# Gather stage of a cross-attention and product-key expert kernel: two engines' programs from straight code to a loop of two tiles, and nine groups of row slots to eight

**Profile.** The page is one execution under the profiler, slowest core; times in us unless marked ns, Lnnn a source line. Parts: engine busy times, 40 slices in busy tenths (PEclk is TensorE's granted clock), DMA queues, the critical chain, the costliest instruction groups (busy, mean ns, idle before and its releaser), DMA issues.

```text
span 3235.7 us, 36477 instructions
## 1 busy us (share of the span) xinstructions
PE 2861.9 (88%) x10310; PEld 1364.6 (42%) x10310; DVE 2406.9 (74%) x5220; ACT 1820.4 (56%) x5589; POOL 2139.9 (66%) x2224
## 2 busy tenths in 40 slices
PE   8999999898888888888888888888888888888877
PEld 6777766333333333333333333333333333333322
DVE  5888715887777777777777777777777777777765
ACT  3566502666565565656565565556565556565554
POOL 1555513677777777777777677777777777777773
PEclk9999999999999999999999999999999999999999
DMA  6222103999999999999999999999999999999996
GB/s 223 82 70 75 38 30 143 387 412 412 412 412 411 412 413 412 411 412 412 412 411 412 410 411 410 404 412 403 412 407 412 406 407 412 406 409 410 403 411 250
DMA packets 324864, 1133.10 MB, mean 350 GB/s; under 512 B 36331, under 2 KB 36971, under 8 KB 324024
## 3 DMA queue, kind: packets, MB, share of 16 engines
q0 software_dynamic: 294912, 1073.87, 83.0%
q1 hardware_dynamic: 29088, 56.41, 4.9%
q10 hardware_dynamic: 664, 0.50, 0.1%
HBM read 1113.87 MB, written 16.78 MB: 349 GB/s over the span
## 4 chain that ended last, share of the span: by engine, by line
DMA 43%; PE 16%; POOL 12%; issue 11%; DVE 4%; ACT 0%; POOLq 0%; DVEq 0%; ACTq 0%
DMA rows<-in_table,expert_idx 39%; PE banks L1327 11%; POOL rows L785 11%; DMA expert_more_rows<-in_table,expert_idx 4%; PE banks L1306 2%; POOL expert_more_rows L785 1%; DVE expert_diag L980 1%; PE banks L1241 1%; DVE expert_top_i L889 1%; DVE rows L966 1%; PE banks L1253 0%; DVE expert_top_s L881 0%; DVE expert_coef L972 0%; PE banks L1282 0%; DVE banks L858 0%
## 5 line engine op out<-in xcount | busy, mean ns | idle before, releaser
L785 POOL DMA_INDIRECT rows<-in_table,expert_idx x1824 | 1723.5, 945 | 670.6 <-issue 561.1
L1327 PE MATMUL banks<-rows,expert_diag 128*128 128x512 f32 x3648 | 1711.7, 614 | 311.4 <-DVE expert_diag L980 311.0
L1150 ACT ACTIVATE rows<-rows 128x512 f32<-128x512 f32 x1824 | 1124.2, 617 | 950.6 <-DVE rows L966 950.6
L966 DVE TENSOR_TENSOR rows<-rows,banks 128x2048 f32<-128x2048 f32 x456 | 1042.8, 2287 | 547.4 <-DMA rows<-in_table,expert_idx 545.8
L1327 PEld LDWEIGHTS banks<-rows,expert_diag 128*128 128x128 f32 x3648 | 680.0, 194 | 1299.5 <-issue 730.3
L1306 PE MATMUL banks<-amat,expert_xnT 128*128 128x512 f32 x992 | 465.2, 592 | 2.0 <-ACT banks L1141 1.3
L980 DVE TENSOR_TENSOR expert_diag<-banks,expert_coef 128x512 f32<-128x512 f32 x512 | 347.2, 678 | 0.7
L1150 ACT ACTIVATION_READ_ACCUMULATOR rows<-rows 128x1 f32 x1824 | 339.9, 186 | 0.0
L1306 PEld LDWEIGHTS banks<-amat,expert_xnT 128*128 128x128 f32 x992 | 188.3, 190 | 238.7 <-issue 229.1
L785 POOL DMA_INDIRECT expert_more_rows<-in_table,expert_idx x224 | 212.8, 950 | 81.5 <-issue 73.7
L1327 PE MATMUL banks<-expert_more_rows,expert_diag 128*128 128x512 f32 x448 | 208.7, 609 | 37.5 <-DVE expert_diag L980 37.3
(11 more groups left out here) (125 smaller groups left out, 2085.5 us busy)
## 6 DMA issues: line engine op xcount, KB each, us to landing
rows<-in_table,expert_idx POOLq DMA_INDIRECT x1824, 10.5
attention_xT_t<-in_x_T SPq DMA_DIRECT2D x32, 256.0 KB, 3.0
attention_x_t<-in_x SPq DMA_DIRECT2D x32, 256.0 KB, 3.0
x_dram<-rows SPq DMA_DIRECT2D x32, 256.0 KB, 2.0
expert_x_t<-x_dram SPq DMA_DIRECT2D x32, 256.0 KB, 6.1
out_y<-expert_x_t SPq DMA_DIRECT2D x32, 256.0 KB, 6.1
rows<-in_w_q SPq DMA_DIRECT2D x4, 1024.0 KB, 6.5
rows<-in_w_qT SPq DMA_DIRECT2D x4, 1024.0 KB, 8.7
```

The source lines that it names most:

```text
L785: pool.indirect_dma_start(four(n)[:, k, :], None, table[:, :], bass.IndirectOffsetOnAxis(ap=idx[:, t % 2, at:at + 1], axis=0))\
L966: return dve.tensor_tensor(down, down, xn_ps[:, par, :].unsqueeze(1).to_broadcast([P, HALF, D]), ALU.mult)
L1150: ins = act.activation(down, down, ACT.Copy, accum_out=hid[:, j % RING, k:k + 1])
L1327: mm = pe.matmul(out_ps[:, par, :], diag[:, j % RING, k, :], four(t * HALVES + j)[:, k, D:2 * D], start=(j == 0 and k == 0), stop=(j == HA ...
```

**Timings so far.**

| what | value |
|---|---|
| median of three runs | 3235.7 us |
| the profiled execution: its own time, its span | 3237.84 us, 3235.7 us |
| busy share of the span: PE, DVE, ACT, POOL | 88%, 74%, 56%, 66% |
| granted TensorE clock | 0.984 |
| queue of the indirect DMAs | 294912 packets, 1073.87 MB, 83.0% of 16 engines' span |
| HBM traffic over the span | 349 GB/s |

**Reference program.**

```python
x = x + xattn(layernorm(x), ctx, ctx, mask, wq, bq, wk, bk, wv, bv, wo, bo)   # 16 heads, 77 context tokens
x = x + ffn(layernorm(x), w_q, bn_gamma, bn_beta, keys, down_embed, up_embed)

def ffn(x, ...):                       # H = 8 heads, 128 x 128 experts, 8 picked by each head
    q = batchnorm(x @ w_q)             # over all tokens
    sim = einsum('pbnhd,hkpd->pbnhk', q, keys)
    sx, ix = top_k(sim[0], 8); sy, iy = top_k(sim[1], 8)
    scores, pk = top_k(sx[..., :, None] + sy[..., None, :], 8)       # of the 64 pairs
    indices = (ix * 128 + iy) at pk
    wd, wu = down_embed[indices], up_embed[indices]                  # 64 rows of each for every token
    h = gelu(einsum('bnd,bnhkd->bnhk', x, wd))
    h = softmax(scores) * h
    return einsum('bnhk,bnhkd->bnd', h, wu)
```

**Change tried.** The number of groups falls from nine to eight, all of them in `rows`; the ninth group's buffer is gone, and the keys, which had shared it, get a buffer of their own. As 16 half heads are a multiple of eight groups, the group of a half head no longer depends on the tile. Pool and TensorE then run their steps in a hardware loop: tiles 0 and 1 ahead of it as straight code, then a loop whose body has two tiles, with 15 turns on Pool and 13 on TensorE (whose last four tiles are straight code again). In the loop the counts that the engines wait for come from the loop's register. VectorE and ScalarE stay straight code. Coefficients are two half heads behind the products, before as after.

```diff
@@ -57,7 +57,7 @@
-GROUPS = SLOTS // HALF + 1
+GROUPS = SLOTS // HALF
@@ -656,13 +656,12 @@
-    more_rows = sb("more_rows", [P, HALF, 2 * D])
-    keys_sb = more_rows[:, :, :].rearrange("p s n -> p (s n)")[:, 0:QD]
-
-    def four(n):
-
-        g = n % GROUPS
-        return more_rows if g == GROUPS - 1 else rows[:, g * HALF:(g + 1) * HALF, :]
+    keys_sb = sb("keys_sb", [P, QD])
+
+    def four(j):
+
+        g = j % GROUPS
+        return rows[:, g * HALF:(g + 1) * HALF, :]
@@ -719,6 +718,16 @@
+    def run_in_loop(eng, step, tiles_at_end):
+
+        step(0, 0, 0, 3, True)
+        step(1, 1, 0, 3, False)
+        with eng.Fori(1, (NT - tiles_at_end) // 2) as half:
+            for par in range(2):
+                step(half * 2 + par, par, half, 3, False)
+        for t in range(NT - tiles_at_end, NT):
+            step(t, t % 2, t // 2, min(3, NT - 1 - t), False)
@@ -771,21 +780,23 @@
-            for n in range(NT * HALVES):
-                t, j = divmod(n, HALVES)
-                if j % (HALVES // 2) == 0:
-                    wait(pool, "idx_done", t * 2 + j // (HALVES // 2) + 1)
-                if n >= GROUPS:
-                    wait(pool, "up_done", n + 1 - GROUPS)
-                if n == 6:
-                    wait(pool, "amat_done", NM)
-                pool.sem_inc(issued, 1)
-                for k in range(HALF):
-                    at = j * HALF + k
-                    pool.indirect_dma_start(
-                        four(n)[:, k, :], None, table[:, :],
-                        bass.IndirectOffsetOnAxis(ap=idx[:, t % 2, at:at + 1], axis=0))\
-                        .then_inc(row_in[n % GROUPS], 16)
+            def step(t, par, half, more, first):
+                for j in range(HALVES):
+                    if j % GROUPS == 0:
+                        pool.wait_ge(ev["idx_done"], t * 2 + j // GROUPS + 1)
+                    if not first or j >= GROUPS:
+                        pool.wait_ge(ev["up_done"], t * HALVES + j + 1 - GROUPS)
+                    if first and j == 6:
+                        pool.wait_ge(ev["amat_done"], NM)
+                    pool.sem_inc(issued, 1)
+                    for k in range(HALF):
+                        at = j * HALF + k
+                        pool.indirect_dma_start(
+                            four(j)[:, k, :], None, table[:, :],
+                            bass.IndirectOffsetOnAxis(ap=idx[:, par, at:at + 1], axis=0))\
+                            .then_inc(row_in[j % GROUPS], 16)
+
+            run_in_loop(pool, step, 0)
@@ -1325,7 +1336,7 @@
                     for k in range(HALF):
                         mm = pe.matmul(out_ps[:, par, :], diag[:, j % RING, k, :],
-                                       four(t * HALVES + j)[:, k, D:2 * D],
+                                       four(j)[:, k, D:2 * D],
@@ -1348,7 +1359,7 @@
-            run(step)
+            run_in_loop(pe, step, 4)
```

More of the change, by code:

```diff
@@ L963, in products @@
             def products(t, par, j):
-                down = four(t * HALVES + j)[:, :, 0:D]
+                down = four(j)[:, :, 0:D]
                 return dve.tensor_tensor(
@@ L1148, in sums_of_products @@
                 for k in range(HALF):
-                    down = four(t * HALVES + j)[:, k, 0:D]
+                    down = four(j)[:, k, 0:D]
                     ins = act.activation(down, down, ACT.Copy, accum_out=hid[:, j % RING, k:k + 1])
```

**After the run.** New time over old: 1.0069, so slower.

The changed kernel took 3258.9 us (3257.6 to 3260.5) beside 3235.8 us for the kernel before: 23.1 us more, a ratio of 1.0069 (95% interval 1.0058 to 1.008). It is slower.

The account below looks back on a forecast made before the run. The prediction took the DMA engines to bound the gather stage, with Pool a close second. It summed 3235.7 us + 5 for the start + 4 for loop jumps to 3245 us, with a range of 3227 to 3285 us.

Parts of the forecast that it names:

- What bounds the stage: Gather stage, from about 570 us: DMA engines full at 409 to 412 GB/s, 5.09 us for each half head.
- Pool a close second: Gather stage: Pool's issues and gaps take 4.92 us for a half head, against 5.09 us on the DMA engines.
- The start, +5 us forecast: Start of the gather stage: one group fewer filled before the first release while DMAs would stand idle, +5 us.
- The steady rate, no change forecast: Rest of the gather stage: with 17.4 us of lead left of 22.53, DMA engines stay full, no change.
- The loops, +4 us forecast: Pool's 15 loop jumps: about covered by its gain on the DMAs; +4 us for jumps meeting a short queue.
- register work would come between the issues: Slower rival on Pool: 0.3 us more in a half head makes Pool the bound at 5.22 us, +67 us; no separate chance.
- the loop would win back 15 us: Faster rival: 409 for 412 GB/s comes from fetching straight code; loop regains up to 15 us, near 3226 us; faster 0.17.

**Why the prediction was right in its direction and short in its size.**

The forecast was 3245 us (3227 to 3285), slower; measured were 3258.9 us, 23.1 us more than the kernel before. In what follows the period is the interval between the starts of VectorE's products for successive half heads, and the lead is the time from the end of Pool's last issue for a half head to the start of its products.

**The main cause.** The gather stage is bound by the DMA engines, and they write a 4096-byte row faster to a place that starts on a multiple of 512 bytes than to one that starts 128 bytes past it. In the kernel before, eight of nine groups of row slots started 128 bytes past (byte 49280 and on) and the ninth on a multiple (byte 182272). The change took away just the ninth. Moving that buffer by 128 bytes, with the buffers behind it 512 bytes further on and no instruction changed, made the kernel before 15.8 us slower (3238.2 to 3254.0 us). Moving all eight groups of the changed kernel by 384 bytes made it 60 us faster (3258.9 to 3198.4 us), while a DMA share of 1.03 went with 420 in place of 409 GB/s and the median period fell from 5.12 to 4.99 us. The packets of the row queue, the same 294912, took 83.0% of a span of 3258.2 us before that move and 82.6% of 3197.9 us after it, that is 2704 and 2641 us of each DMA engine. The Trainium skill, page "DMA: Bandwidth & Descriptors", section "How a descriptor splits into AXI transactions", says that a descriptor is split into transactions that start at multiples of 256 bytes, so that for one that starts off them bytes are fetched that it does not use, and these cost beats of 32 bytes. Its account is of bytes that are fetched; to take it for these writes is an inference. By that rule a row of 4096 bytes at 128 past would need 132 beats for 128, an estimate of 3.1% more; the period of 5.12 for 4.99 us is 2.6% more, so the trace comes near it in size. What happens inside the DMA engines is not shown by these runs, and neither a multiple of 256 that is none of 512 nor another distance than 128 bytes was tried.

**What bounds the stage.** The forecast said the DMA engines, with no compute engine full and Pool a close second. That held: the changed kernel keeps the DMA share of 1.03, and VectorE's waiting for rows grew by 25 us (605.4 to 630.8 us), about as much as the time. One reading was incomplete: Pool waited for TensorE not 79 but 89 times from 1000 to 3100 us (75.4 us for 68.3), as the ninth group's own rows were left out.

**The start, +5 us forecast.** One group fewer is filled before the first release, and a DMA-bound stage pays for the idle time. That held: holding back the ninth group at the start alone, with nine groups in use afterwards, cost 5.9 us (3236.7 to 3242.6 us).

**The steady rate, no change forecast.** This is the step that failed. The forecast counted the ninth group only as lead: the DMAs' time from issue to use would fall from 22.5 to 17.4 us and the engines would stay full. Both are true: the median lead became 17.4 us, and cutting the half heads in flight to eight while nine buffers were kept gave 17.0 us of lead and cost 6.6 us, all at the start (seven in flight, with 11.6 us of lead, cost 10.4 us). But the buffers were taken for alike, and full engines for engines of a fixed rate. With the ninth buffer the fast place went, and that makes some 0.5 us a tile, about 17 us in all (23.1 less the 5.9 of the start; 15.8 measured by the moved buffer). Two lines of the profile before could have raised the doubt: VectorE waited 545.8 us for rows before 456 products, 1.20 us each, but before the 56 products of the ninth buffer 59.6 us, 1.06 us each.

**The loops, +4 us forecast.** Nothing: with both loops undone the changed kernel took 3258.8 us, with them 3258.9. The forecast's reason, that Pool gains on the DMAs and covers a jump, fits, but 4 us of the sum were spent on it. Without them the sum would have been 3241 us, 18 us short: that the measured time still lies within the range is owed to a range made wide for other paths, and not to the sum.

**The rivals.** That register work would come between the issues and make Pool the bound (+67 us) did not happen: Pool's median gap between two issues stayed at 0.30 to 0.31 us, from group to group too. Its price of 67 us was also too high, as the 5.09 us for a half head that it started from take all of the 412 GB/s for rows: the mean period was 5.23 us in the kernel before, and 2.10 MB of rows in that time are 401 GB/s. That the loop would win back 15 us lost to the fetching of straight code did not happen either. The step from 412 to 409 GB/s late in the kernel before does not come from the straight code of Pool and TensorE, as it is there with their loops as well (409 to 406); VectorE and ScalarE ran straight code in every kernel, so their part is open.

**Rival causes tested.** Two edits meant to shift the release of the groups (coefficients one half head behind with eight groups, 3255.5 us; three behind with nine, 3298.7 us) decided nothing. Each made a new wait, the first of 103 us on TensorE for ScalarE, the second of 619 us on VectorE. The plain limit on half heads in flight decided it.

The accounting: start 5.9 us, the lost fast place 15.8 us, together 21.7 of 23.1 us. The remaining 1.4 us is within the intervals, of 3 to 6 us to either side.

**What to carry to other kernels.**

Where DMA engines bound a stage, look at the byte at which each buffer starts and not only at the number of buffers; a few hundred bytes of filling ahead of the largest DMA destination can be worth more than a whole extra buffer (here 60 us for 384 bytes in each partition, and 23 us for 16 KB). Compare the same operation by destination: one buffer whose products come 0.18 us sooner after those before them (4.945 for 5.12 us, in the median) is a clue. And to test whether depth matters, limit what is in flight and keep the buffers, as moving work between half heads changes other waits.

**What the runs showed of the hardware that was not expected.**

- A DMA share of 1.03 went with 409, 412 and 420 GB/s according to where the rows were written. A full DMA engine is not one at a fixed rate.
- The effect adds up group by group. With one fast group of nine, the median period into it was 0.175 us shorter, and one more period in the round 0.07 us; 0.245 us in each of 57 rounds is 14 us, of the 15.8 us measured.
- Most of a half head's rows are there long before the last. Its four DMAs count 64 landings, 16 for each. In the changed kernel 56 of them had come 5.6 us (median) after the end of Pool's last issue, the last one 17.4 us after it; in the kernel before 8.0 and 22.3 us; with seven half heads in flight 5.6 and 11.5 us. So a shorter lead shortened mostly the wait for the last eighth. This looks as if a few engines had a long queue and the others a short one, and it would explain why the rate did not depend on the lead, but no run isolated it, and the DMA share of 1.03, a mean of the sixteen, shows none of them idle. The Trainium skill, page "DMA: Bandwidth & Descriptors", section "Latency and other measured facts", says that two of the sixteen, 7 and 15, are usually slower in traces; the landings here do not tell which engines lag.
- Counts from a register seem to cost something, but off the path. In about half of the places where the chain of the changed kernel goes from TensorE's release to Pool's next issue, 0.8 us pass, as in this piece. With both loops undone 0.30 us is the rule there, though 0.8 us occurs in straight code too (twice). The time did not move.

```profile
1275.05 0.02 POOLq L791
1275.07 0.76 issue
```
